# A graph network with dense experts: transposes moved by one step, the router's bias on VectorE, 256 columns sorted early, and a convolution with one-hots made a set ahead

**Profiler page.** One profiled execution on the slowest core, in us unless ns is written; L12 is line 12 of the kernel. 1 busy time (PEld: TensorE's weight loads), 2 busy tenths in 40 slices (PEclk: granted clock), 3 DMA queues, 4 the chain that ended last, 5 costly groups with the idle time before them and its releaser, 6 DMA issues.

```text
span 5522.5 us, 87430 instructions
## 1 busy us (share of the span) xinstructions
PE 3939.2 (71%) x21816; PEld 2638.9 (48%) x21817; DVE 3221.0 (58%) x8881; ACT 1707.5 (31%) x2980; POOL 3993.5 (72%) x4121
## 2 busy tenths in 40 slices
PE   0000096559999999999867667665778988888884
PEld 0000044545555555555555555554555555565553
DVE  7789878973443444434466666665654444444446
ACT  4886471002222222222211111110333434434332
POOL 1777777777777777777777777776777777777771
PEclk9999996559999999999978888886779898999896
DMA  8222435730000000000033333335011111111116
GB/s 293 52 54 53 114 59 120 178 108 7 7 11 7 7 7 6 8 8 6 10 116 102 102 103 103 102 101 126 2 18 32 28 30 30 28 32 29 31 30 248
DMA packets 498274, 346.31 MB, mean 63 GB/s; under 512 B 369871, under 2 KB 417500, under 8 KB 495740
## 3 DMA queue, kind: packets, MB, share of 16 engines
q0 software_dynamic: 144768, 148.57, 12.8%
q1 hardware_dynamic: 303416, 114.45, 8.2%
q10 hardware_dynamic: 49988, 82.30, 4.7%
HBM read 234.63 MB, written 109.57 MB: 62 GB/s over the span
## 4 chain that ended last, share of the span: by engine, by line
POOL 50%; issue 22%; DMA 11%; PE 8%; DVE 5%; SPq 3%; ACT 1%; POOLq 0%; DVEq 0%; ACTq 0%
POOL rec L832 34%; POOL rD L868 10%; POOL rH L856 7%; PE psum L2048 4%; DMA rH<-xl,mring 3%; DMA rD<-rA 3%; DMA rD<-gat,mring 2%; PE psum L2122 2%; DMA rec<-rD,iring 2%; SPq L648 1%; PE psum L1901 1%; DMA mring<-rec 1%; PE psum L2158 0%; DVE rD L887 0%; DVE rD L889 0%
## 5 line engine op out<-in xcount | busy, mean ns | idle before, releaser
L832 POOL DMA_INDIRECT rec<-pring,iring x1422 | 1397.3, 983 | 439.1 <-issue 439.1
L868 POOL DMA_INDIRECT rD<-gat,mring x1072 | 1018.5, 950 | 348.3 <-issue 336.4
L832 POOL DMA_INDIRECT rec<-rD,iring x782 | 775.2, 991 | 343.7 <-issue 237.2
L856 POOL DMA_INDIRECT rH<-xl,mring x832 | 799.8, 961 | 290.3 <-issue 248.7
L2048 PE MATMUL psum<-rO,rH 128*128 128x128 f32 x3328 | 543.9, 332 | 338.5 <-DMA rH<-xl,mring 274.8
L2048 PEld LDWEIGHTS psum<-rO,rH 128*128 128x128 f32 x3328 | 504.4, 240 | 382.9 <-issue 253.0
L1744 ACT ACTIVATE rH<-psum,bnf 128x512 f32<-128x512 f32 x416 | 323.4, 777 | 810.0 <-PE psum L1965 810.0
L1357 DVE TENSOR_TENSOR rB<-rB,psum 128x256 f32 x832 | 350.0, 421 | 355.0 <-PE psum L2048 238.6
L1255 DVE SCALAR_TENSOR_TENSOR rX<-psum,gate,rX 128x256 f32 (+1 forms) x416 | 181.1, 479 | 602.2 <-issue 522.4
L2122 PE MATMUL psum<-rB,rS 128*128 x832 | 475.6, 712 | 4.3 <-issue 4.3
L2130 PE MATMUL psum<-rS,rH 128*128 128x256 f32 x1664 | 414.9, 406 | 3.0 <-DVE ham L1492 3.0
(11 more groups left out here) (317 smaller groups left out, 7127.8 us busy)
## 6 DMA issues: line engine op xcount, KB each, us to landing
rec<-rB SPq DMA_DIRECT2D x60, 528.0 KB, 14.7
rS<-rec ACTq DMA_DIRECT2D x120, 264.0 KB, 2.8
rD<-in_edge_attr SPq DMA_DIRECT2D x45, 544.0 KB
rec<-pring,iring POOLq DMA_INDIRECT x1422
rD<-gat,mring POOLq DMA_INDIRECT x1072
rB<-experts_out SPq DMA_DIRECT2D x7, 2048.0 KB, 11.5
rH<-xl,mring POOLq DMA_INDIRECT x832
experts_out<-ham ACTq DMA_DIRECT2D x52, 256.0 KB
```

The source lines that it names most:

```text
L832: pool.indirect_dma_start(into, bass.IndirectOffsetOnAxis(ap=iring[:, s, c:c + 1], axis=0), record, None).then_inc(s_sc[s], 16)
L856: pool.indirect_dma_start(rows1[:, s * SC + c, :], None, xl_d[:], bass.IndirectOffsetOnAxis(ap=mring[:, s, c * R1:c * R1 + 1], axis=0)).th ...
L868: pool.indirect_dma_start(r2[:, s, c * GW:(c + 1) * GW], None, gat_d[:], bass.IndirectOffsetOnAxis(ap=mring[:, s, c * R2:c * R2 + 1], axis ...
```

**Old kernel.**

| what | us |
|---|---|
| median of 3 runs | 5526.48 (5523.81 to 5533.49) |
| the profiled execution: time, span | 5524.31, 5522.5 |
| busy PE, PEld | 3939.2 (71%), 2638.9 (48%) |
| busy DVE, ACT | 3221.0 (58%), 1707.5 (31%) |
| busy POOL | 3993.5 (72%) |
| chain that ended last | POOL 50%, issue 22%, DMA 11%, PE 8%, DVE 5% |
| granted clock of TensorE, mean | 0.87 |

**Computes.**

```python
n0 = layernorm(x)
sums, counts = segment_sum(edge_attr, src), segment_sum(1, src)          # 64 attributes an edge
x = x + relu(concat([n0, sums / max(counts, 1), u]) @ W1 + b1) @ W2 + b2
n1 = layernorm(x)                                                        # 8 experts, all used
w = softmax(mean(n1, axis=0) @ Wr + br)                                  # (the batch is 1: per token)
x = x + einsum("bfed,fe->bfd", relu(bn(relu(bn(n1 @ W1[e])) @ W2[e])) @ Wo[e] + bo, w)
support = layernorm(x) @ hamilton                                        # 256 x 256
x = x + tanh(batchnorm(segment_sum(edge_weight * support[src], dst)))
# the fourth: graph attention over edge_index gives top-2 gates of 4 experts (256 -> 512 -> 256, GELU)
x = x + moe(layernorm(x), gates(GAT(layernorm(x), edge_index)))
```

**Change tried.** Four things. (1) 256 instead of 192 columns of records 2 are sorted early, so 64 fewer are scattered before the convolution; and the first scatter is cut in parts of 4, 14 and 5 instead of 4, 13 and 6. (2) In the dense stage, `turn1` (the transposes of the next group's tokens) comes behind `first 2`. (3) The router's bias is added by VectorE instead of by a one-row matmul of TensorE. (4) In the convolution VectorE makes the one-hots of a set before it adds the sums of the set before, and TensorE does the 8 products of a set and then the two columns of its sort, which were between the products.

```diff
--- before.py
+++ after.py
@@ -109,11 +109,11 @@
     NB = g0.buckets
     MR = 5
     SETS = 4
-    PARTS = [c * 2 * g0.stage for c in (4, 13, 6)]
+    PARTS = [c * 2 * g0.stage for c in (4, 14, 5)]
     STARTS = [sum(PARTS[:q]) for q in range(len(PARTS) + 1)]
     part_chunks = [-(-((c * P + NB * (P - 1)) // P) // (SETS * SC)) * SETS * SC for c in PARTS]
     CH0 = [sum(part_chunks[:q]) for q in range(len(PARTS) + 1)]
-    SORTED, SORTED_LATER = 6, 6
+    SORTED, SORTED_LATER = 8, 6
     assert STARTS[-1] == g0.cols
     BYDVE = 28
     assert g1.buckets == g2.buckets == NB and NB % MR == 0 and BYDVE % 2 == 0
@@ -229,7 +229,7 @@
         EW1, EW2, EWo = (rB.take(NX, KD, H1) for _ in range(3))
         attr = rB.take(TG, EA)
         gb2r = rB.take(D)
-        brr = rB.take(NX, rows=1)
+        brr = rB.take(NX)
         wr = rB.take(KD, NX)
 
         rS = Region("rS", NE * KD * H2 + NE * KF * D)
@@ -407,7 +407,7 @@
         weights = [(gw1u, gW1[D + EA:, :]), (wrep[0:32, :], t["L1_gnn_weight"]), (wrep[32:64, :], t["L1_gnn_weight"]),
                    (wrep[64:96, :], t["L1_gnn_weight"]), (wrep[96:128, :], t["L1_gnn_weight"]),
                    (gw1, by_k(gW1[0:D, :])), (gw1e, gW1[D:D + EA, :]), (gw2, by_k(t["L0_gnn_W2"])), (gb2r, row(t["L0_gnn_b2"]).broadcast_to([P, D])),
-                   (brr, row(t["L0_ffn_br"])), (wr, by_k(t["L0_ffn_Wr"])), (wg[:], by_k(t["L1_ffn_W_gat"]))]
+                   (brr, row(t["L0_ffn_br"]).broadcast_to([P, NX])), (wr, by_k(t["L0_ffn_Wr"])), (wg[:], by_k(t["L1_ffn_W_gat"]))]
         for q, name in enumerate(("att_src", "att_dst", "b_gat", "ln_gamma", "ln_beta")):
             vector = t["L1_ffn_" + name]
             vector = vector.rearrange("(a h) k -> a (h k)", a=1) if q < 2 else row(vector)
@@ -572,7 +572,7 @@
 
 
         BACK = ("first", "second", "third")
-        order = [("second", 0), ("first", 1), ("third", 0), ("second", 1), ("turn1", 0), ("first", 2), ("third", 1), ("mlp1", 0),
+        order = [("second", 0), ("first", 1), ("third", 0), ("second", 1), ("first", 2), ("turn1", 0), ("third", 1), ("mlp1", 0),
                  ("second", 2), ("first", 3), ("third", 2), ("mlp2", 0), ("second", 3), ("first", 4), ("third", 3), ("second", 4),
                  ("turn2", 0), ("first", 5), ("third", 4), ("logits", 0), ("second", 5), ("first", 6), ("third", 5),
                  ("second", 6), ("first", 7), ("third", 6), ("hand", 0), ("second", 7), ("first", 0), ("third", 7)]
@@ -1289,9 +1289,11 @@
 
                         v.wait_ge(s_lg, past(f, 1, 1))
                         lg = bank[3][:, 0:TG * NX].rearrange("p (t e) -> p t e", e=NX)
-                        d.add(v.tensor_reduce(gmx[:], lg, AX, ALU.max))
+                        d.add(v.tensor_tensor(gate_next[:], lg, brr.unsqueeze(1).broadcast_to([P, TG, NX]), ALU.add))
                         own()
-                        v.tensor_tensor(gate_next[:], lg, gmx[:].unsqueeze(2).broadcast_to([P, TG, NX]), ALU.subtract).then_inc(s_sh, 1)
+                        d.add(v.tensor_reduce(gmx[:], gate_next[:], AX, ALU.max))
+                        own()
+                        v.tensor_tensor(gate_next[:], gate_next[:], gmx[:].unsqueeze(2).broadcast_to([P, TG, NX]), ALU.subtract).then_inc(s_sh, 1)
                         v.wait_ge(s_ex, past(f, 1, 1))
                         d.add(v.tensor_reduce(gsm[:], gate_next[:], AX, ALU.add))
                         own()
@@ -1318,7 +1320,7 @@
 
             def dense_counted(part, f, g, hid, y):
                 if part == "both":
-                    d.enter(f[0], 3 * NORM + 1 + 2 + TG + 3 + 1 + NX * TG)
+                    d.enter(f[0], 3 * NORM + 1 + 2 + TG + 4 + 1 + NX * TG)
                 if part == "back":
                     d.leave(GROUPS - 1)
                 dense(part, f, g, hid, y)
@@ -1333,35 +1335,45 @@
             signal(s_szero)
             v.wait_ge(s_ssb, 16)
 
-            def convolution(i, sorting):
-
-                for s in range(2):
-                    v.wait_ge(s_m1[s], past(i, 16, 16))
-                    v.wait_ge(s_mm1[s], past(i, SC, FREE))
-                    record = mring[:, s, :].bitcast(F32)
-                    for c in range(SC):
-                        v.tensor_scalar(oh[:, s * SC + c, :], iota[:], record[:, c * R1 + 1:c * R1 + 2], record[:, c * R1 + 2:c * R1 + 3], ALU.is_equal, ALU.mult).then_inc(s_oh1[s], 1)
-                for s in range(2):
-                    if sorting:
-                        for j in range(s * (PER_TURN // 2), (s + 1) * (PER_TURN // 2)):
-                            u = past(i, PER_TURN, j)
-                            place_onehots(at16c, where16c, iota16c, pos_c, chunk_c, j % SR, bass.ds(u, 1), u + (SORT_A + SR + 1))
-                    _, at = nc.values_load_multi_w_load_instructions(off1[:, bass.ds(past(i, 2 * SC, s * SC), SC)], engines=DVE_ONLY, min_val=0, max_val=(TILES - 1) * P, skip_runtime_bounds_check_because=CLAMPED)
-                    for c in range(SC):
-                        p_ = s * (SC // 2) + c // 2
-                        if c % 2 == 0:
-                            v.wait_ge(s_mm1[s], past(i, SC, c + 2 + FREE))
-                        own()
-                        a = big[:, :, bass.ds(at[c], P)]
-                        sums_ = bank[4 + p_ % 4][:, (c % 2) * KD * P:(c % 2 + 1) * KD * P].rearrange("p (k n) -> p k n", k=KD)
-                        d.add(v.tensor_tensor(a, a, sums_, ALU.add))
-                        if c % 2:
-                            signal(s_pair)
-
-            with v.Fori(0, SORT_TURNS) as i:
-                d.enter(i, 2 * SC)
-                convolution((i, 0), True)
-            d.leave(SORT_TURNS)
+            def make_onehots1(i, s, sorting):
+
+                v.wait_ge(s_m1[s], past(i, 16, 16))
+                v.wait_ge(s_mm1[s], past(i, SC, FREE))
+                record = mring[:, s, :].bitcast(F32)
+                for c in range(SC):
+                    v.tensor_scalar(oh[:, s * SC + c, :], iota[:], record[:, c * R1 + 1:c * R1 + 2], record[:, c * R1 + 2:c * R1 + 3], ALU.is_equal, ALU.mult).then_inc(s_oh1[s], 1)
+                if sorting:
+                    for j in range(s * (PER_TURN // 2), (s + 1) * (PER_TURN // 2)):
+                        u = past(i, PER_TURN, j)
+                        place_onehots(at16c, where16c, iota16c, pos_c, chunk_c, j % SR, bass.ds(u, 1), u + (SORT_A + SR + 1))
+
+            def add_sums1(i, s):
+
+                _, at = nc.values_load_multi_w_load_instructions(off1[:, bass.ds(past(i, 2 * SC, s * SC), SC)], engines=DVE_ONLY, min_val=0, max_val=(TILES - 1) * P, skip_runtime_bounds_check_because=CLAMPED)
+                for c in range(SC):
+                    if c % 2 == 0:
+                        v.wait_ge(s_mm1[s], past(i, SC, c + 2 + FREE))
+                    own()
+                    a = big[:, :, bass.ds(at[c], P)]
+                    sums_ = bank[4 + c // 2][:, (c % 2) * KD * P:(c % 2 + 1) * KD * P].rearrange("p (k n) -> p k n", k=KD)
+                    d.add(v.tensor_tensor(a, a, sums_, ALU.add))
+                    if c % 2:
+                        signal(s_pair)
+
+            def convolution(i, last, sorting):
+
+                d.enter(i[0], 2 * SC)
+                make_onehots1(i, 0, sorting)
+                add_sums1(last, 1)
+                make_onehots1(i, 1, sorting)
+                add_sums1(i, 0)
+
+            make_onehots1((None, 0), 0, True)
+            make_onehots1((None, 0), 1, True)
+            add_sums1((None, 0), 0)
+            with v.Fori(0, SORT_TURNS - 1) as i:
+                convolution((i, 1), (i, 0), True)
+            d.leave(SORT_TURNS - 1)
 
             v.wait_ge(s_smm, SORT + 2 * SR)
             v.wait_ge(s_tab, 16)
@@ -1379,9 +1391,10 @@
             d.add(v.tensor_tensor(from_, from_, hi_i, ALU.add))
             signal(s_merged)
             with v.Fori(0, C1 - SORT_TURNS) as i:
-                d.enter(i, 2 * SC)
-                convolution((i, SORT_TURNS), False)
+                convolution((i, SORT_TURNS), (i, SORT_TURNS - 1), False)
             d.leave(C1 - SORT_TURNS)
+            add_sums1((None, C1 - 1), 1)
+            own()
 
 
             with v.Fori(0, GROUPS - 1) as i:
@@ -2008,8 +2021,7 @@
                         pe.wait_ge(s_xTv, past(f, 2, 2))
                         for j in range(TG):
                             for k in range(KD):
-                                pe.matmul(bank[3][:, j * NX:(j + 1) * NX], xT[:, k, cols(j)], wr[:, k, :], start=(k == 0), stop=False)
-                            mm = pe.matmul(bank[3][:, j * NX:(j + 1) * NX], ones[0:1, :], brr, start=False, stop=True)
+                                mm = pe.matmul(bank[3][:, j * NX:(j + 1) * NX], xT[:, k, cols(j)], wr[:, k, :], start=(k == 0), stop=(k == KD - 1))
                         mm.then_inc(s_lg, 1)
                     if kind == "first":
                         if e == 0:
@@ -2047,8 +2059,8 @@
                             at = (c % 2) * KD * P + k * P
```

(4 more changed lines are left out.)

**Estimate beforehand.** GpSimd's issue of indirect transfers was taken to bound nearly the whole kernel, with TensorE's chain deciding the gathers' start. Gathers 17 us earlier and 25 us from the convolution made -42 us: 5484 us, range 5452 to 5514.

**Outcome.** New time over old: 1.0029, so close to no change.

The changed kernel takes 5544.84 us (median of 10 runs, 5539.08 to 5547.64) against 5528.49 us before (10 runs, 5523.68 to 5533.49). The ratio is 1.0029, with a 95% interval of 1.0019 to 1.0038: 16 us slower, where 42 us less was forecast. The profiled executions have spans of 5542.9 and 5522.5 us, 20.4 us apart.

What follows compares the result with a forecast made beforehand.

Steps and rivals of the forecast that it cites:

- The 83 us of scatters: GpSimd ahead of the convolution's gathers: 64 fewer scatters at 983 + 309 ns each take 83 us off its chain.
- 67 were counted: Dense stage on TensorE: 50 us from the moved transposes and edge means' wait, plus 17 us from the router's bias.
- which chain decides: End of the dense stage: TensorE's chain, not GpSimd's shortened one, sets the gathers' start, 17 us earlier.
- the delay of the dense stage: Ahead of the dense stage: 64 columns sorted early cost 59 us, so it starts about 54 us later.
- The price of a column: Early sort: each column sorted early costs 0.92 us, 59 us for 64.
- VectorE's waits on records: From the early sort to the dense stage: VectorE, otherwise busy, had waited only 5.6 us for records.
- 50 us for the moved transposes: 12 looped dense groups: "first 2" ahead of turn1 covers 3.5 of 4.9 us, and the edge means' wait; about 50 us.
- its case for a slower kernel: Dense stage: moved transposes only wait elsewhere (copies, lower clock); gathers 33 us later, time 5535 or 5560 us; slower 0.08.
- the router's bias, 17 us: Dense stage: taking the router row off TensorE gives about 17 of its 21.0 busy us.
- the convolution, 25 us: Convolution: of GpSimd's 40 us of waits, one-hots made a set ahead free rows in time and save 25 us.

**Why the prediction was wrong.**

The prediction was 5484 us, 42 us faster; the kernel became 16 us slower.

**The main cause.** Sorting 64 more columns ahead of the edge means puts them on VectorE's and TensorE's way to the dense stage, and that way, with the dense stage behind it, ends last. The dense stage starts 68.4 us later (1294.0 against 1225.6 us), is 39.2 us shorter, where 67 were counted, and the gathers of the convolution start 26.0 us later. The 83 us of scatters that GpSimd was spared become idle time: it waits 107.8 us for the last tokens. With 192 columns and the old parts (4, 13 and 6) put back into the changed kernel it took 5521.37 us, 0.9983 of the kernel before (0.9973 to 0.9992). With the larger sort and the new parts (4, 14 and 5) as the only change the kernel took 1.0091 times as long as before (1.0074 to 1.0108), with GpSimd idle for 145.8 us ahead of the gathers. With 224 columns and the old parts in the changed kernel the two chains stood closer, GpSimd waited 25.6 us, and the kernel took 5507.16 us, ratio 0.9962 (0.9950 to 0.9975).

**Right: which chain decides.** The prediction said that TensorE's chain, and not the 83 us taken off GpSimd, would set the start of the gathers. It did.

**Too small: the delay of the dense stage, 54 us for 68.4.** The price of a column held: 57.6 / 64 = 0.90 us, for 0.92. But some 5 us were taken off for VectorE's waits on records. These did fall, from 5.6 to 1.9 us, but VectorE's waits for TensorE at the same line rose from 4.5 to 7.4 us, so that hardly anything was given back. And the parts of 4, 14 and 5 were counted as free because the chunks stay 960. They are not: the sort began 7.0 us later and what follows it took 3.8 us more. Across the kernels measured the sort began at 672.8, 674.6, 674.9 and 674.5 us with the old parts, at 679.8, 679.7, 677.2 and 678.0 with the new ones; from the sort's last one-hots to the dense stage it was 365 to 366 us with the old and 369 to 371 with the new. That is on average 4.5 us ahead of the sort and 4.2 behind it. The prediction counted chunks and left out the slots ahead of the sort; which instructions make up these two costs stays open.

**The step that failed: 50 us for the moved transposes, of which a few came.** The prediction took TensorE's wait of 4.9 us a group for normed tokens and put 3.5 us of products into it. The wait is only the first of a row: VectorE makes the tokens, then the edge means, then adds the outputs of "third 0", and TensorE needs all three. One group of the changed kernel (VectorE and TensorE in order of time):

```profile
1580.42 1.38 DVE L1224 TENSOR_SCALAR rD<-rX,lnmv,rstd 128x256 f32 x4
1581.91 1.09 PE L1961 MATMUL psum<-ident,rD 128*128 128x128 f32 x8 [1.36 <-DVEq L882]
1581.95 1.22 DVE L1265 TENSOR_TENSOR rX<-rX,rB 128x1024 f32 x1
...
1583.61 0.74 DVE L1272 TENSOR_SCALAR rB<-rS,cmx 128x64 f32 x4
1584.55 1.03 PE L2003 MATMUL psum<-ident,rB 128*64 128x128 f32 x4 [1.54 <-DVEq L882]
1584.80 1.67 DVE L1245 SCALAR_TENSOR_TENSOR rX<-rS,gate,rX 128x256 f32 x4 [0.45 <-DVE rB L1272]
1586.60 1.66 DVE L1255 SCALAR_TENSOR_TENSOR rX<-psum,gate,rX 128x256 f32 x4
1587.53 5.38 PE L1992 MATMUL psum<-rB,rH 128*128 128x256 f32 x16 [1.94 <-DVE rX L1255]
```

VectorE has no gap over 0.5 us here, while TensorE waits three times: 1.36 + 1.54 + 1.94 = 4.84 us. In a group of the kernel before it waited twice, 4.60 + 1.17 = 5.77 us:

```profile
1522.35 1.51 PE L1948 MATMUL psum<-ident,rD 128*128 128x128 f32 x8 [4.60 <-DVEq L882]
1525.03 1.03 PE L1990 MATMUL psum<-ident,rB 128*64 128x128 f32 x4 [1.17 <-DVEq L882]
```

With "first 2" moved ahead, nothing is left between the transposes and "third 1", which needs the bank that VectorE has yet to read. So the wait was handed on to the next two consumers of the same engine. With the transposes alone put back the kernel took 5553.01 us, 8 us more by the medians, and these waits summed to 83.0 us over the dense stage instead of 74.7. Its dense stage was 4.6 us longer, which is no more than the spread of single executions: four kernels with the moved transposes and otherwise the same dense code took 1477.3 to 1488.0 us. And where the router's bias stayed on TensorE, the moved transposes gained nothing: of two kernels with 256 columns and that bias, the one with the old place of the transposes had a dense stage of 1515.9 us, the one with the new place 1530.5. The prediction had named this as its case for a slower kernel, though for copies or the clock and not for VectorE's row of work: with none of the 50 us it put the gathers 33 us later. They came 26.0 us later.

**Too small: the router's bias, 17 us for 28 to 47.** Bringing the one-row products back into the changed kernel lengthened its dense stage from 1483.0 to 1530.5 us and the kernel by 54 us. Two things are in this. The first is TensorE's time for them: of two kernels with 256 columns and the transposes in the old place, the one with the products had a dense stage of 1515.9 us and the one without them 1487.6, 28.3 us less, where both ran for some 82 us at half the full clock between 1400 and 2700 us. The second is the clock. The changed kernel spent 79 us of that stretch at half the clock, and with the products back it was 116 us; by an estimate from these two numbers the half speed costs (116 - 79) / 2 = some 19 us. The 47.5 us by which the dense stage grew, less the 28.3, are 19.2. In that kernel eight products behind one router took 6.38 us instead of 3.68. But this is no fixed price. In the same stretch the five kernels without the one-row products each had 11 falls of the clock to half, and the three with them had 21, 20 and 12. The 21 are of the kernel before, the 12 of the kernel with the larger sort alone, whose dense code is the same; there the clock stayed at 1.00 behind one router (its row, with the clock as the third number from the end):

```profile
1767.09:1777.40 10.31, 10.31 (x42) 6.32 (x41) 3.50 (x11) 2.56 (x4) 7.87 (x9) 1.00 0.03 1
```

Its dense stage was 6.3 us shorter than before. That is no accident of one execution: the mean granted clock was 0.874 to 0.877 in all four runs of that kernel and 0.866 to 0.871 in all 28 runs of the kernel before beside the experiments. The rows show the clock at 0.5 or 1.0 of full, and a mean of 0.83 over 15 us is a mix of both. The Trainium skill ("TensorE: Matmul & The Clock Gate", "What's actually happening") has this gate only ever at half or at the full 2.4 GHz, by how busy the engine has been lately. With its two levels the rows agree. Why the stretch behind the router comes in one kernel and not in another with the same instructions stays open; the two differ in when the dense stage runs and in the scatters beside it.

Together the dense stage won 39.2 us where 67 were counted: too much from the transposes, too little from the bias. Step by step it went from 1522.2 to 1515.9 us with the larger sort alone, to 1487.6 with the bias on VectorE as well, and to 1483.0 with the transposes moved; by the spread of single executions only the 28.3 us in the middle are large enough to be sure of.

**Mis-sized: the convolution, 25 us for 5.** The prediction took all idle time of GpSimd over 0.30 us a gather, 40 us, and let the new order remove most. From the first to the last gather it was 1084.2 us before and 1079.0 after; with the old convolution but the larger sort it was 1079.6, so that even the 5 us are not surely the new order's. All six kernels with the new order had 1074.6 to 1079.5. No run changed the convolution alone, so its share stays open within a few us. TensorE's waits show that the reorder did what it does, and that it was not what bound (before, then after):

```profile
PE psum L2048 <- DMA rH<-xl,mring: 255.3, 78, 10.9
PE psum L2048 <- DVE rO L1343: 63.4, 20, 7.5
```

```profile
PE psum L2060 <- DMA rH<-xl,mring: 332.0, 100, 8.4
PE psum L1903 <- DVEq L882: 21.5, 1, 21.5
PE psum L2060 <- DVEq L882: 9.5, 4, 8.9
PE psum L2060 <- DVE rO L1344: 0.2, 1, 0.2
```

The 63.4 us of waits for one-hots fell to 0.2, and turned into waits for gathered rows: the gathers keep their pace of 1.25 us each, 832 x 1.25 = 1040 us. Of the 40 us of idle time counted as waits, some 14 are a pause of GpSimd, 2 us longer than the usual 0.30, after 113 gathers and then after every 112 (seven of them), the same in both kernels (one of each):

```profile
2907.49 0.94 POOL L856 DMA_INDIRECT rH<-xl,mring  x1 [2.26 <-issue]
```

```profile
2934.57 0.94 POOL L856 DMA_INDIRECT rH<-xl,mring  x1 [2.31 <-issue]
```

and another 5 are the wait for the last records. Only about 9 us were single waits for TensorE, eight of them, each 1.0 to 1.3 us over the usual 0.30. They did go, but the kernel with the old convolution and the larger sort had only three of them. In all, GpSimd's idle time between the gathers fell by 11.0 us (285.3 to 274.3), and the gathers themselves took 5.8 us more (805.6 against 799.8). That GpSimd pays for each indirect transfer by itself is what the Trainium skill ("DMA: Bandwidth & Descriptors", "SWDGE vs HWDGE vs iDMA") leads to expect, as software on that engine writes their descriptors; here the median gather took 0.946 us in both kernels, which agrees.

**The sum.** 68.4 - 39.2 = 29.2 us for the dense stage, by which the last store comes later; the first gather 26.0 us later, as it no longer waits for fresh records; the convolution's 5.2 us off: 20.8, of the 20.4 us between the spans. The forecast had the kernel 42 us faster. Of the 62 us between the two, 14 are the later start of the dense stage, 28 what it did not gain and 20 the convolution.

**What to carry to other kernels.**

When two chains arrive at a join within a few us, as at 2755.0 and 2762.3 us here, work moved from one to the other helps only up to the balance: each column moved cost one chain 0.9 us and spared the other 1.3 us. In the kernel before there was nothing to win by this: the larger sort alone made it 50 us slower. Only with the shorter dense stage, and 192 columns, did the last store come 54 us ahead of the gathers; from there 32 columns more brought the ratio to the kernel before from 0.9983 down to 0.9962, and 64 more brought it up to 0.9998 (all with the old parts). Of the 54 us some 4 pass from the store's issue to the gather, so the balance, by an estimate from these traces, lies at 50 / (0.9 + 1.3), or some 23 columns. Before filling a wait of one engine with other work, read on in the engine it waits for: if that engine is busy without a gap through the next hand-overs, the wait returns at the next of them. And idle time over the usual issue gap is not all a wait for the others; list the gaps by size and place first.

**What the runs showed of the hardware.**

- GpSimd pauses after 113 indirect gathers and then after every 112, 7 turns of its loop of 16: idle 2.1 to 2.3 us instead of 0.30, seven times in the 832 gathers of both kernels. What it does there is not shown.
- TensorE's granted clock can fall to half without a wait of TensorE: in the kernel with the bias back on TensorE the engine had no gap from 1499.6 us on, came to the router's small products at 1536.6, and the clock fell from 1.00 to 0.50 at 1539.2 and came back at 1545.8. The eight products right behind the router took 6.38 us there, and 3.68 us in the changed kernel, where the clock stayed at 1.00.
- How often it falls is not given by the instructions alone. Between 1400 and 2700 us the five kernels without the one-row products had 11 stretches at half the clock each; the three with them had 21, 20 and 12, and those with 21 and 12 have the same dense code. What decides between them is not shown.
